# Products that nobody reads in three waits of TensorE, in a two-layer delta-rule, MoE, LRU and FFN kernel

## The edit

Three f32 products of a memset tile run before the first projection; `keep_busy(n, b)` issues n fp32r products of 512 columns into bank b, and no engine reads what they write. It is called three times in `ramp2` and once in `dense` with m = 1. There the wait for `lg_ready` also moves behind `delta_turn`, ahead of `delta_in`.

```diff
+            def keep_busy(n, b):
+                for _ in range(n):
+                    mm(bank[b][:, :], wmh[:, 0:128], wmh[:, 0:W])
...
+            pe.wait_ge(S["warm_in"], 1)
+            for _ in range(3):
+                mm(bank[7][:, :], a1[:, 0:128], a1[:, :])
             for m in range(3):
                 pe.wait_ge(S["wtap_done"], m + 1)
                 project(0, m)
...
                 attention_x()
+                keep_busy(6, 0)
                 head_sums(a)
+                keep_busy(7, 0)
                 attention_heads(a)
                 gram(s, 0)
                 attention_var(a)
+                keep_busy(6, 0)
                 router(a)
...
             def dense(m, a, f, inv=0):
                 if a is not None:
-                    pe.wait_ge(*after("lg_ready", a))
+                    if not isinstance(m, int) or m != 1:
+                        pe.wait_ge(*after("lg_ready", a))
...
+                    if isinstance(m, int) and m == 1:
+                        keep_busy(8, 1)
                     delta_turn(a, 0)
...
                     if a is not None:
+                        if first and m == 1 and e == 0:
+                            pe.wait_ge(*after("lg_ready", a))
                         (delta_state if e % 2 else delta_in)(a, e // 2)
...
         def _(pool):
+            G.memset(a1[:, :], 1.0).then_inc(S["warm_in"], 1)
```

More of the change, by code:

```diff
@@ L187, in low_of @@
             return part_of(p, wml, wfl)
-        names = """w_in cst_in conv_in0 conv_in1 conv_in2 x_in pk_half pk_stored pk_loaded tb_in fw_in ws_in0 ws_in1 ws_hi ws_lo xs_in tt_stored
+        names = """w_in cst_in conv_in0 conv_in1 conv_in2 x_in pk_half pk_stored pk_loaded tb_in fw_in ws_in0 ws_in1 ws_hi ws_lo warm_in xs_in tt_stored
             ws_sum ws_mean ws_cen s3_row s3_read cen_ready w3_scaled wo_sum wo_mean wo_cen
```

## The program it belongs to

```python
def _L0_attn_ref(hidden_states, Wq, Wk, Wv, conv_q, conv_k, conv_v, Wb, Wmix, norm_w, Wo):
    q = silu(causal_depthwise_conv(x @ Wq.T, conv_q))      # k and v alike
    beta = sigmoid(x @ Wb.T)
    o, S = delta_rule_chunkwise(qh, kh, vh, beta)          # chunks of 32, 4 heads of 32
    mix = sigmoid(x @ Wmix.T)
    o = mix * o + (1.0 - mix) * v_token
    o = o * rsqrt(mean(o * o) + EPS) * norm_w              # over each head
    return o.reshape(b, l, h * dv) @ Wo.T

x = L0_attn_hidden_states
x = _layernorm(x + _L0_attn_ref(x, ...))
x = _layernorm(x + _L0_ffn_ref(x, router_w, w1, w2))       # 8 experts, top 2, GELU, hidden 256
x = _layernorm(x + _L1_attn_ref(x, a_param, w_in, w_a))    # gated linear scan over the tokens
x = _layernorm(x + _L1_ffn_ref(x, ...))                    # ternary weights: gated SiLU, two 512x512 layers, out
```

## The kernel as it stood

| | before |
|---|---|
| median of 3 runs | 815.6 us |
| profiled execution, its own time | 813.3 us |
| span of the profile | 811.3 us |
| mean granted TensorE clock | 0.962 |
| PE busy | 756.6 us (93%) |
| DVE busy | 576.8 us (71%) |
| ACT busy | 498.2 us (61%) |
| POOL busy | 490.3 us (60%) |
| PE's share of the chain that ended last | 70% |

### One profiled run, no edit

One profiled execution on the slowest core, in us unless ns is written; L12 is line 12 of the kernel. 1 busy time (PEld: TensorE's weight loads), 2 busy tenths in 40 slices (PEclk: granted clock), 3 DMA queues, 4 the chain that ended last, 5 costly groups with the idle time before them and its releaser, 6 DMA issues.

```text
span 811.3 us, 11355 instructions
## 1 busy us (share of the span) xinstructions
PE 756.6 (93%) x3492; PEld 582.5 (72%) x3492; DVE 576.8 (71%) x1150; ACT 498.2 (61%) x799; POOL 490.3 (60%) x503
## 2 busy tenths in 40 slices
PE   6999997889899799899989999999999999999996
PEld 4777784667587577767777778777877786777775
DVE  4786788697649757786778678777777777676553
ACT  5877644434935485468546854775577467777763
POOL 0069699269968666787676357534744474286353
PEclk9999898789969899999999999999999999999998
DMA  4134526323131401122013211300130120021000
GB/s 137 50 113 133 164 77 184 107 80 89 42 97 48 127 16 28 40 71 72 28 40 113 57 27 53 103 26 27 63 92 26 36 63 19 1 78 40 1 14 13
DMA packets 47820, 52.68 MB, mean 65 GB/s; under 512 B 2784, under 2 KB 32224, under 8 KB 47776
## 3 DMA queue, kind: packets, MB, share of 16 engines
q1 hardware_dynamic: 47776, 52.13, 22.0%
HBM read 38.62 MB, written 13.50 MB: 64 GB/s over the span
## 4 chain that ended last, share of the span: by engine, by line
PE 70%; DVE 12%; POOL 8%; issue 5%; ACT 3%; DMA 1%; DVEq 0%; SPq 0%; ACTq 0%; POOLq 0%
PE bank L466 70%; POOL fbl L1353 3%; POOL acc L1361 2%; DVE sexp L1622 1%; DVE spread L1614 1%; POOL tmp L1294 1%; POOL tpm L1297 1%; DVE m L1671 1%; DVE x L1605 1%; DVE fbl L1821 1%; DMA xs<-in_xh 1%; POOL texp L1321 1%; DVE yg L1632 1%; DVE x3h L1838 1%; DVE pk L1454 1%
## 5 line engine op out<-in xcount | busy, mean ns | idle before, releaser
L1353 POOL TENSOR_TENSOR fbl<-hf,fbh 128x512 fp32r<-128x512 f32 x64 | 90.0, 1406 | 47.7 <-ACT fbh L1145 47.6
L1133 ACT ACTIVATE hf<-bank 128x512 f32<-128x512 f32 x64 | 38.3, 598 | 117.1 <-PE bank L466 97.0
L1294 POOL TENSOR_TENSOR tmp<-apm,tpm 128x31 f32<-128x31 f32 (+15 forms) x124 | 72.9, 588 | 44.4 <-DVE apm L1486 36.5
L1821 DVE TENSOR_TENSOR fbl<-hf,fbh 128x512 fp32r<-128x512 f32 x64 | 68.7, 1073 | 38.1 <-ACT fbh L1139 38.1
L1297 POOL TENSOR_TENSOR tpm<-tpm,tmp 128x31 f32<-128x31 f32 (+15 forms) x124 | 77.0, 621 | 9.7
L1361 POOL TENSOR_TENSOR acc<-acc,yg 128x512 f32<-128x512 f32 x48 | 69.7, 1453 | 20.8 <-DVE yg L1632 20.8
L1396 POOL TENSOR_TENSOR fbl<-hf,fbh 128x512 fp32r<-128x512 f32 x28 | 37.0, 1324 | 72.6 <-DVE fbh L1888 72.6
L466 PE MATMUL bank<-fal,wfh 128*128 128x512 f32 x160 | 67.7, 423 | 0.0
L466 PE MATMUL bank<-fbl,wmh 128*128 128x512 f32 x128 | 60.0, 469 | 8.1 <-POOL fbl L1353 5.0
L466 PE MATMUL bank<-fah,wfh 128*128 128x512 f32 x160 | 62.5, 390 | 0.0
L466 PE MATMUL bank<-fah,wfl 128*128 128x512 f32 x160 | 62.3, 389 | 0.0
(11 more groups left out here) (241 smaller groups left out, 2153.2 us busy)
## 6 DMA issues: line engine op xcount, KB each, us to landing
gb<-gt SPq DMA_DIRECT2D x64, 256.0 KB, 3.2
pk<-pack SPq DMA_DIRECT2D x7, 1280.0 KB, 7.1
pack<-pk SPq DMA_DIRECT2D x5, 1280.0 KB, 6.9
ws<-in_wf SPq DMA_DIRECT2D x11, 256.0 KB, 3.0
pack<-pk SPq DMA_DIRECT2D x4, 640.0 KB, 3.8
xs<-in_xh SPq DMA_DIRECT2D x8, 262.0 KB, 2.8
xt<-in_xh SPq DMA_DIRECT2D x8, 262.0 KB, 2.9
ws<-in_wm SPq DMA_DIRECT2D x8, 256.0 KB, 3.7
```

Source lines behind the costliest of these rows:

```text
L1133: A.activation(hf[:, 0, :], bank[4][:, :], ACT.Gelu).then_inc(S["gelu_done"], 1)
L1294: G.tensor_tensor(m, a, r, ALU.mult).then_inc(S["t_mul"], 1)
L1353: G.tensor_tensor(fbl[:, sl, :], hf[:, 1, :], f32(fbh[:, sh, :]), ALU.subtract)\
L1821: tt(fbl[:, sl, :], hf[:, 0, :], f32(fbh[:, sh, :]), ALU.subtract).then_inc(S["lo0"], 1)
```

## A guess before measuring

Where the change acts, TensorE was taken to carry the chain at half clock. Gains of 2.3 + 4.5 + 4.5 = 11.3 us, less about 1.3 us lost later, left 10 us: 805.6 us, range 801.0 to 811.5.

## Measured

Faster: a run takes 1.5% less time than it did.

| | before | after |
|---|---|---|
| median, same chip | 815.15 us | 802.73 us |
| profiled execution, its own time | 813.3 us | 804.78 us |
| span of the profile | 811.3 us | 803.0 us |
| mean granted TensorE clock | 0.962 | 0.974 |

The ratio is 0.985, with a 95% interval of 0.9807 to 0.9893. Run once more with other executions of both kernels, the change had 0.989 (0.9842 to 0.9939; medians 811.71 and 802.79 us). Single times of one kernel spread by several us here (35 of the kernel before went from 807.69 to 817.28 us), so ratios are taken within one set of runs, and a trace is one execution out of that spread. A ratio is worked out from the single times of its set and is not exactly the quotient of the two medians.

The account below looks back on a forecast made before the run.

Parts of the forecast that it names:

- The start: Before the first projection: 38 matmuls at 0.25 us take 9.5 us instead of 11.83, gaining 2.3 us.
- The tail: First tile's attention tail: at full clock two TensorE stretches shorten by about 7 us, of which 4.5 us were counted.
- The second tile: Second tile's delta products: filling the lg wait shrinks the 12.32 us behind it by about 7 us, counted as 4.5.
- The loss of 1.3 us further on: Later in the kernel, where VectorE and GpSimd take over the chain: about 1.3 us of the gain is lost.
- The way to the other side: Clock falls anyway; unread products take 0.41 us each, overrun waits, delay real ones: 818.5 us; chance of slower 0.05.

## Afterwards

### Why the prediction was right, and where its terms were off

The prediction was 805.6 us, 10 us faster, with a range of 801.0 to 811.5 us; measured were 802.73 us, ratio 0.985 (0.9807 to 0.9893), and 0.989 in a second set of runs. The cause is the one it named: TensorE carried the chain at half clock (1.2 GHz) behind three of its waits, and unread products in those waits let the real products behind them run at full clock (2.4 GHz). At the start the first products came every 0.24 us instead of every 0.43 us. At the second tile (the experts of tile 1 with the delta rule of tile 2) the small products ran at a granted clock of 1.00 in all four traces with the unread products, and it fell to 0.50 there in all four traces without them. In the first tile's attention tail the stretch up to the next tile's first state product took 20.35 to 24.85 us in the three traces with unread products and 25.87 to 30.0 us in the five without. Each part was run alone: the start had 0.9966 of the time before, the tail 0.9951, the second tile's part 0.9955. Together they make 0.0034 + 0.0049 + 0.0045 = 0.0128 of 814 us, or 10.4 us, so the parts add up to about what the whole change gains; as each ratio is uncertain by 2 to 3 us, this is no sharp test. That the total lies so near the forecast is in part luck: the parts were forecast at 11.3 us and came to 10.4 us, and a loss of 1.3 us that was taken off the sum did not come.

The Trainium skill, "TensorE: Matmul & The Clock Gate", section "Part 1: The HAM clock gate", says that the throttled state is the default and that activity of TensorE releases it. The traces here agree: with the wait filled the granted clock stayed at 1.00 in the second tile's small products, without that it fell to 0.50. The same section says that the point at which the clock rises at the start of a kernel varies from run to run. The traces here show such a variation for its fall in the middle of a kernel: two traces of the changed kernel have the clock at 0.50 and at 1.00 in the same stretch from 144 to 152 us.

**The start, forecast at 2.3 us: right in kind, a little large in the first trace of the changed kernel.** The first real product begins as early as before (6.60 against 6.66 us), and the products behind it follow at 0.24 us instead of 0.43 us. The first tile's beta product, which follows them, came 1.84 us earlier. The forecast counted 38 products at 0.25 us, 9.5 us; they took 10.05 us, of which 0.16 us is a wait for weights of a later set whose load TensorE had caught up with. Alone, this part took the kernel from 814.12 to 811.68 us, ratio 0.9966 (0.9938 to 0.9995), or 2.8 us.

**The tail, forecast at 4.5 us: the average is near, the single execution is not fixed.** The forecast took the unread products as holding the clock. Within the tail they did in every trace: with them the router began about 9.7 us behind the head sums, and 13.2 us before. What happens behind the router differs. From the head sums to the first state product of the next tile the kernel before took 26.17 us. With the unread products it took 20.35 and 20.72 us in the two traces where the clock stayed at full (the whole change run again, and the tail's products alone), and 24.85 us in the one where it fell to half at about 143 us (the first trace of the whole change), in the first expert products, so that the small Gram and delta products behind them ran at half clock; there 3.6 us had been gained up to the router and only 1.3 us were left at the state product. Four more traces of kernels whose tail is as before took 25.87 to 30.0 us. Over 12 executions the tail alone had 0.9951 (0.9915 to 0.9987), which is 4.0 us of 814.

**The second tile, forecast at 4.5 us of a possible 7 us: the size was near, the reason for the reduction was wrong.** The forecast took 7 us down to 4.5 us because the small products might lose the clock. They kept it: the granted clock was 1.00 all through them, and the last of them, the gate's turn, came 11.7 us behind the router's product instead of 16.7 us. By the end of the gate's turn 5.8 us of the 7 us were gained. What took part of the gain was a store. VectorE may overwrite the buffer fbl only when the first half of the last tile's packed data, which lies in the same memory, has been stored. That store takes 3.92 us on the chain and starts when VectorE has read the Gram products, so TensorE's wait for VectorE ahead of the first state product grew from 1.43 to 4.04 us. At that state product the gain within this part was 3.6 us (7.56 less the 3.94 us that stood at the router). Run alone, this part had 0.9955 (0.9925 to 0.9984), 3.7 us. Moving the wait for lg (VectorE's copy of the router's result) behind the turn product, without unread products, had 0.9987 (0.9959 to 1.0015), and in its trace the clock fell to 0.50 as before; so the runs cannot tell the share of the reordering by itself from none.

**The loss of 1.3 us further on did not come.** The forecast took it off because VectorE and GpSimd carry the chain over later. From the second tile's first state product, 7.56 us earlier, to the end, 8.3 us earlier, nothing was given back: this rest takes 575.4 us before and 574.7 us after, and 574.6 to 575.8 us in all eight traces. So whatever sets one trace apart from another happens ahead of that product.

**The way to the other side** was that the clock falls all the same and the unread products take 0.41 us each and overrun their waits. The clock did fall once behind the tail, but the unread products themselves ran at about 0.25 us each and left 0.28, 0.89 and 0.84 us of the tail's three waits idle and 0.27 us of the second tile's, so they pushed nothing back.

What stays open: how often each of the two courses behind the tail occurs, since three traces with the tail's products are too few to count, and what decides in one execution whether the clock falls there. Nor is it settled how much the tail adds to the other two parts: the whole change was 4.2 us below the change without the tail's part by the medians, but 2.0 us by the ratios.

### What to carry to other kernels

Where the granted clock reads 0.50 in a stretch of TensorE that lies on the chain, look at the wait ahead of it: filling that wait with products nobody reads was worth 3 to 4 us on average here, by the ratios of the three parts, for 2 to 5.5 us of unread products. They ended before the wait did in every place; no run here shows what happens when they do not. Ask next what ends last once these products are twice as fast (here a store of 3.92 us), since that bounds the gain. In this kernel a further such place is left: in seven of the eight traces the granted clock falls to 0.50 at 85 to 88 us, in small products behind a wait of about 1.1 us that the change does not fill; whether filling it would pay was not tried. And take several executions before judging such a change: one trace of the same kernel gained 1.3 us in the tail, another 5.8 us.

### What the runs showed of the hardware

- The granted clock in the records did not show the slow start. In the first 3.3 us of products it read 1.00 while eight took 3.3 us, the spacing (0.41 to 0.43 us) of stretches whose clock reads 0.50; with TensorE busy since 1.3 us the same products took 0.24 us each. There the spacing was the surer sign.
- What the clock does in a run of small products of 64 columns is not settled by their size. At the second tile before, TensorE was busy with them from 219.94 to about 232 us and the clock stayed at 0.50; after, it was busy with the same products for some 6 us at 1.00, coming from large ones. But in the first tail before, the clock rose from 0.50 to 1.00 in the midst of such products (at about 151.5 us, 1.8 us behind the last of six large ones at half clock), and in the first trace of the changed kernel it fell in the midst of others (at about 85.3 us, after 2 us of them without a pause behind a wait of 1.14 us).
- Two executions of the same program differ by 4.5 us over one stretch (24.85 and 20.35 us from head sums to state product), with the granted clock at 0.50 in one and 1.00 in the other.
- The spread of one kernel's times goes with its mean granted clock. Of 35 executions of the kernel before, the five below 809 us have 0.972 or 0.973 and the four above 817 us have 0.958. So a handful of executions with another mix of the two levels can move a median by several us.
